# Spare products on TensorE during four layer norms and one routing

## The edit

`keep_warm(n, at)` issues n products of `ones_b` and `pick` (96 rows, 512 columns, bf16) into bank `at`; nothing reads them, and nothing is waited for or signalled. Twelve go into bank 6 behind the last product of the layer norms of FFN1, FFN2, ATTN3 and FFN3, ahead of the wait for `h`. In FFN3 there are 18 more behind the scoring, ahead of the wait for the choice, and 16 more behind the turned choice. The wait for FFN1's loads (`pick` is one of them) moves ahead of its norm.

```diff
--- before.py
+++ after.py
@@ -641,9 +641,15 @@
                             pe.wait_ge(sem("wT_ready"), 3)
                         variance(b - 1)
 
-            def stage_norm(s):
+            def keep_warm(n, at):
+
+                for _ in range(n):
+                    mm(bank(at), ones_b[0:KSTACK, :], pick[:, 0:TT, :])
+
+            def stage_norm(s, spare=0):
 
                 layer_norm(s)
+                keep_warm(spare, 6)
                 pe.wait_ge(ln_done, NB * s + NB)
 
 
@@ -965,8 +971,8 @@
                            t == 0 and row is None, t == NT - 1, skip_group_check=True)
                 m.then_inc(sem("route_scored"), 1)
 
-            stage_norm(FFN1)
             pe.wait_ge(sem("ffn1_loaded"), 16 * N_FFN1)
+            stage_norm(FFN1, 12)
             score_tokens(router1[:], E1, 0, router1_row)
 
             for b in range(NB):
@@ -1161,7 +1167,7 @@
             project_out(NB - 1)
 
 
-            stage_norm(FFN2)
+            stage_norm(FFN2, 12)
             pe.wait_ge(sem("ffn2_loaded"), 64)
             score_tokens(wg2[:], E2, 6)
             def up2(n):
@@ -1205,7 +1211,7 @@
                     down2(n - DOWN_LAG)
 
 
-            stage_norm(ATTN3)
+            stage_norm(ATTN3, 12)
             pe.wait_ge(sem("attn3_loaded"), 16 * 9)
             for b in range(NB):
                 mm(bank(b), w_3[:, W_IN, :], h[:, b, :]).then_inc(sem("proj3_done"), 1)
@@ -1223,14 +1229,16 @@
                 mm(bank((0, 1, 6, 7)[b]), w_3[:, W_OUT, :], st3[:, b, :]).then_inc(sem("batch_out"), 1)
 
 
-            stage_norm(FFN3)
+            stage_norm(FFN3, 12)
             pe.wait_ge(sem("ffn3_loaded"), 48)
             score_tokens(wT[:, WROUT3, 0:E3], E3, 0, router3_row)
+            keep_warm(18, 6)
             pe.wait_ge(sem("route_weights"), 2)
             for b in range(NB):
                 for t in range(TT):
                     m = mm(psum[0:E3, 1 + b, t * P:(t + 1) * P], chosen3[:, b * TT + t, :], eye_b[:], skip_group_check=True)
                 m.then_inc(sem("rows3_turned"), 1)
+            keep_warm(16, 6)
 
             def turn_out(b):
                 pe.wait_ge(x_ready, x_before(FFN3) + b + 1)
```

## The computation

```python
x = x + _L1_ffn_ref(_layernorm(x, axis=-1), ...)   # FFN1: 16 experts with a capacity, and a shared one
x = x + _L2_attn_ref(_layernorm(x, axis=-1), ...)  # ATTN2: state space
x = x + _L2_ffn_ref(_layernorm(x, axis=-1), ...)   # FFN2: 8 experts
x = x + _L3_attn_ref(_layernorm(x, axis=-1), ...)  # ATTN3: gated linear recurrence
x = x + _L3_ffn_ref(_layernorm(x, axis=-1), ...)   # FFN3: 8 experts

def _layernorm(x, axis=-1, eps=1e-05):
    m = jnp.mean(x, axis=axis, keepdims=True)
    v = jnp.var(x, axis=axis, keepdims=True)
    return (x - m) / jnp.sqrt(v + eps)

# FFN3, the last stage
logits = flat @ router_weight.T + router_bias
scores = jax.nn.softmax(logits, axis=-1)
_, topk_idx = jax.lax.top_k(scores, K)             # K = 2 of E = 8
y = jnp.einsum('th,ehk->tek', flat, weight) + bias[None]
sel = jnp.take_along_axis(y, topk_idx[:, :, None], axis=1)
out = sel.sum(axis=1).reshape(b, s, h)
```

## The kernel as it stood

| | before |
|---|---|
| median of 3 runs | 1224.28 us (1222.42 to 1224.61) |
| the profiled execution | 1232.39 us, span 1230.5 us |
| TensorE busy with products | 1045.3 us (85%) |
| VectorE busy | 624.9 us (51%) |
| ScalarE busy | 514.7 us (42%) |
| mean granted TensorE clock | 0.93 |
| the chain that ended last: TensorE | 61% |

### Its profile

The page is one execution under the profiler, slowest core; times in us unless marked ns, Lnnn a source line. Parts: engine busy times, 40 slices in busy tenths (PEclk is TensorE's granted clock), DMA queues, the critical chain, the costliest instruction groups (busy, mean ns, idle before and its releaser), DMA issues.

```text
span 1230.5 us, 11596 instructions
## 1 busy us (share of the span) xinstructions
PE 1045.3 (85%) x3653; PEld 455.9 (37%) x3688; DVE 624.9 (51%) x1117; ACT 514.7 (42%) x957; POOL 182.6 (15%) x160
## 2 busy tenths in 40 slices
PE   5898989899799999998891995867777999999568
PEld 3354454545222222222530662322223444443233
DVE  2213131332688878671240443579995555554445
ACT  4312121223157667677320443666654322224720
POOL 9000000000000000000055551056661000000000
PEclk9799999999789999999796997979999999999769
DMA  9600000003011212104001432000000211110022
GB/s 195 219 2 0 0 0 0 0 24 61 11 55 42 64 40 66 40 21 139 1 27 41 114 96 74 0 1 0 1 0 1 86 52 52 52 35 0 0 80 93
DMA packets 66198, 54.86 MB, mean 45 GB/s; under 512 B 18056, under 2 KB 58013, under 8 KB 66052
## 3 DMA queue, kind: packets, MB, share of 16 engines
q1 hardware_dynamic: 63844, 51.49, 15.1%
q0 software_dynamic: 2304, 2.76, 0.7%
HBM read 42.17 MB, written 13.77 MB: 45 GB/s over the span
## 4 chain that ended last, share of the span: by engine, by line
PE 61%; issue 14%; DVE 13%; ACT 7%; SPq 2%; DMA 2%; POOL 1%; DVEq 0%; ACTq 0%; POOLq 0%
PE psum L597 59%; ACT sb_scr L1261 5%; DVE sb_scr L1741 3%; DVE sb_scr L1995 2%; DVE sb_scr L2004 2%; ACT psum L1261 1%; DVE sb_small L1702 1%; PE psum L1048 1%; SPq L355 1%; PE psum L1030 1%; DVE sb_h L1605 0%; DVE sb_scr L1643 0%; DMA sb_down<-L_ffn_w_down 0%; DVE sb_scr L1642 0%; SPq L347 0%
## 5 line engine op out<-in xcount | busy, mean ns | idle before, releaser
L1261 ACT ACTIVATE sb_scr<-psum 128x512 f32<-128x512 f32 (+3 forms) x656 | 327.1, 538 | 472.7 <-PE psum L597 359.9
L597 PE MATMUL psum<-sb_h,sb_wide 128*128 128x512 f32 (+1 forms) x448 | 223.9, 607 | 1.3 <-DVE sb_scr L1672 1.3
L1741 DVE TENSOR_REDUCE sb_scr<-psum 128x2 f32<-128x1024 f32 x128 | 154.3, 1223 | 43.8 <-PE psum L597 43.2
L597 PE MATMUL psum<-sb_scr,sb_wide 128*128 128x512 f32 x256 | 129.7, 592 | 0.6 <-DVE sb_scr L2045 0.3
L597 PEld LDWEIGHTS psum<-sb_h,sb_wide 128*128 128x128 f32 x448 | 85.4, 196 | 96.3 <-issue 95.8
L565 POOL DMA_INDIRECT expert_in<-sb_scr x32 | 31.3, 979 | 589.0 <-DVE sb_scr L1890 579.5
L1685 DVE TENSOR_SCALAR sb_scr<-psum,sb_b 128x512 f32<-128x512 f32 x48 | 36.0, 751 | 152.9 <-PE psum L597 143.0
L597 PE MATMUL psum<-sb_kstack,sb_qstack 96*128 96x512 bf16 x256 | 100.9, 406 | 9.7 <-DVE sb_scr L1741 6.4
L1261 ACT ACTIVATE sb_scr<-psum,sb_b 128x512 f32<-128x512 f32 x60 | 40.8, 687 | 158.2 <-PE psum L597 153.6
L584 POOL TENSOR_TENSOR sb_scr<-sb_scr 128x512 f32<-128x512 f32 x64 | 81.1, 1269 | 104.1 <-ACT sb_scr L1261 104.1
L597 PE MATMUL psum<-sb_qstack,sb_kstack 128*128 128x512 bf16 x234 | 90.8, 393 | 3.6 <-ACT sb_scr L1261 2.2
(11 more groups left out here) (216 smaller groups left out, 1255.4 us busy)
## 6 DMA issues: line engine op xcount, KB each, us to landing
sb_scr<-weight_rows SPq DMA_DIRECT2D x32, 256.0 KB
sb_qstack<-q_bounce SPq DMA_DIRECT2D x48, 96.0 KB
sb_kstack<-k_bounce SPq DMA_DIRECT2D x144, 32.0 KB
sb_scr<-pick_rows SPq DMA_DIRECT2D x8, 512.0 KB
expert_in<-sb_scr SPq DMA_DIRECT2D x4, 645.0 KB, 6.9
sb_scr<-expert_in SPq DMA_DIRECT2D x8, 322.5 KB
expert_out<-sb_scr SPq DMA_DIRECT2D x4, 512.0 KB, 5.7
sb_wide<-L_ffn_W SPq DMA_DIRECT2D x2, 1024.0 KB, 7.0
```

The source lines that it names most:

```text
L597: return nc.tensor.matmul(out_, w, r, start=start, stop=stop, **kw)
L1261: return nc.scalar.activation(out_, in_, func, **kw)
L1741: v.reduce_max(headmax[:, g % 2, t:t + 2, j], banks, AX.X).then_inc(sem("maxed"), 1)
```

## Expected

TensorE was taken to wait at layer norms' ends for ScalarE and VectorE, then score tokens at half clock. Terms: -9 (scorings) + 1 (clock still falling) - 1 (last routing) + 1.7 (later norms) = -7.3 us, giving 1217 us, range 1212 to 1223.

## Measured

The edit hardly moved the run time (-0.39%).

Over 14 runs each, the kernel before has a median of 1224.33 us (1222.21 to 1227.44) and the changed kernel 1220.05 us (1216.29 to 1221.41). The ratio is 0.9961, 95% interval 0.9950 to 0.9972: 0.39% faster, by the medians 4.3 us.

What follows compares the result with a forecast made beforehand.

Steps and rivals of the forecast that it cites:

- each scoring shrinks from about 6.5 us to about 3.4: Token scoring of the routed feed-forwards: spares hold the clock through most of it, so 6.51 us becomes about 3.4.
- about 3 us saved in each of three scorings: Scoring in the three routed feed-forwards: about 3 us each, all on the path, 9 us together.
- the allowance of 1 us: Taken off the 9 us of the three scorings, because the clock will still fall in some of them.
- the 18 spares behind the last scoring fit into the wait of 4.89 us: Last feed-forward, behind the scoring: 18 spares at full clock take 3.9 us and fit into the 4.89 us gap.
- a warm choice and a warm start of the last expert products: Last feed-forward: turning the choice (1.87 us at half clock) and starting products warm saves up to 2 us, 1 counted.
- each norm ends 0.4 us later: Four norms: twelve spares take 2.5 to 2.6 us against a 2.17 us gap, 1.7 us lost in all.
- nothing is to be won before the recurrence: Norm before the linear recurrence: the clock stays at 1.00, so its 12 spares have nothing to win.
- The strongest way to the other side: Scoring's tiny products drop the clock despite spares; 18 spares take 7.7 us, kernel about 1231 us; chance of slower 0.06.

## Review

### Why the forecast of 1217 us had the right cause and a gain too large

The main cause of the gain: 12 products of 512 columns, put into TensorE's wait at the end of a layer norm, keep the granted clock at 1.00 (2.4 GHz) through most or all of the token scoring behind it, which otherwise runs mostly or wholly at 0.50 (1.2 GHz). With such spares in the norms of the three routed feed-forwards alone, the kernel took 1220.13 us against 1224.79 (ratio 0.9956, interval 0.9939 to 0.9973), as much as the whole change gained (0.9961). FFN1, FFN2 and FFN3 below are these three feed-forwards in their order. With products of 8 columns in all the same places, 84 for 12, which keep the engine busy nearly as long (2.33 us against 2.59), nothing was gained: 1.0001 (0.9982 to 1.0019), and FFN2's scoring took 6.53 us again instead of 3.64.

- **Forecast: each scoring shrinks from about 6.5 us to about 3.4.** Nearly held in FFN2 and FFN3, 1 us short in FFN1. They took 3.64 us in FFN2 and FFN3 (6.51 and 5.79 before) and 4.41 in FFN1 (6.85 before). From its router's first product to its end the scoring was 2.9 us shorter in FFN2, 3.0 in FFN1 and 2.2 in FFN3: there the clock had held for its first 1.2 us before too, so 3 us was too much to count. The Trainium skill, page "TensorE: Matmul & The Clock Gate", section "What's actually happening", says of the clock that "the default state is throttled, and activity releases the throttle"; what the wide spares did here agrees. Being busy on the profile was not enough in this case: TensorE was so for 4.00 of 4.00 us, in 606 to 610 us before, at a clock of 0.50, and the spares of 8 columns, which kept it busy too, left the clock to fall 0.5 us into FFN2's scoring, as without any.
- **Forecast: about 3 us saved in each of three scorings, all on the path, less 1 us because the clock would still fall somewhere.** This is the term that failed; the allowance of 1 us was too small. The clock still fell in all three, 2.7 us into FFN1's scoring and just behind the end of the two others. In FFN2 that cost little: its stage took 182.43 us in each trace with its wide spares and 185.53 or 185.54 in those without any that held the clock, 3.1 us saved. In FFN1 the scoring ended 2.8 us sooner after the start of the norm, but the clock was then at half over most of the shared expert's products, 6.06 us instead of 4.80, and the counting products stand behind those on TensorE. From the norm to the counting the gain was 1.5 us (25.15 or 25.16 against 26.62 to 26.65).
- **What was not forecast: part of even that may be lost again.** In the expert and state space stages behind, the three traces with wide spares in FFN1's norm took 261.1 to 261.3 us; three of those without them took 260.0 to 260.1. Counted from the first expert product, the clock came back after 5.3 to 5.6 us in the former and after 3.9 to 4.1 us in the latter. With those 12 spares alone the kernel was not measurably faster (1.0005, interval 0.9987 to 1.0023). Two other traces without them took 262.0 and 266.4 us, so this give-back is possible and not shown. The clock's falls also move in stages that nothing was done to. With spares in FFN1's norm alone it fell at the first products of the linear recurrence, which cost 1.7 us (40.57 us instead of 38.84). With those in FFN2's norm alone FFN3 took 66.08 us, against 64.29 before, so of 3.1 us won 1.8 went again in that trace. With one trace of each kernel it stays open how much of the shortfall is due to this.
- **Forecast: the 18 spares behind the last scoring fit into the wait of 4.89 us behind it, and a warm choice and a warm start of the last expert products are worth about 1 us.** The first half missed. The clock fell at 1166.9 us with the 18 under way, they took 5.67 us from start to start, and the choice was turned 5.5 us behind the scoring instead of 4.9. The second half is mixed: turning the choice took 1.06 us instead of 1.87, but the first expert products still met half clock and took 8.83 us, as before (8.74). Without the 18 and the 16 behind the turned choice they took 9.63, in a range of 8.74 to 9.95 over the traces with no wide spares in FFN3. On balance the last feed-forward took 62.88 and 63.14 us with the 34 spares and 63.18 us with the 12 alone, against 64.2 to 66.1 without: 1.1 to 3.2 us gained, about 2, nearly all of it by the 12.
- **Forecast: each norm ends 0.4 us later, and nothing is to be won before the recurrence.** Both a little off. A norm with 12 wide spares took 10.03 or 10.04 us instead of 9.77 or 9.78, 0.26 us more, so 1 us was lost in all four where 1.7 were counted. Before the recurrence the clock was 1.00 with and without spares in seven of the eight traces, but in the one with spares in FFN1's norm alone it fell there. Leaving out that norm's spares, with the 18 and the 16, cost nothing that can be seen (0.9956 against 0.9961).
- **The sum.** By stages, 1.5 (FFN1) + 3.1 (FFN2) + 2 (FFN3) - 0.15 (the recurrence, 39.00 us against 38.85) is about 6.5 us, and about 5.3 if the expert stage gives back 1.2. The medians say 4.3 us (interval of the ratio: 3.4 to 6.1 us), where 7.3 were forecast. The rest of the shortfall has no cause shown. The time of 1220.05 us lies inside the range of 1212 to 1223.
- **The strongest way to the other side**, that the scoring's tiny products let the clock fall in spite of the spares, was half true: it did fall, but 2.7 us after FFN1's scoring began, with 1.7 us of it left, and just behind the end of the two others. The 18 spares overran as this forecast had it, by 0.6 us and not by 2.8, since they ran only in part at half clock.

The spans of the two profiles differ by 11.7 us and would have credited the change with almost three times what it brought. 5.3 us of that lie in the expert and state space stages, where the profiled execution of the kernel before was unusually slow.

### What to carry to other kernels

Where TensorE waits and then has many tiny products on the critical path, a dozen wide products with nothing depending on them can hold its clock for those, and what they overrun of the wait is paid on the path (0.26 us here). Tiny products in their place did nothing here. Ask next what the clock's later fall will land on: here it moved from the scoring onto large products that the next step of the routing stood behind, which took back nearly half of one stage's gain (1.5 us left of 2.8). Spares for a wait are to be counted at half clock too: 18 that need 3.9 us at full clock took 5.7 and delayed the choice behind them by 0.6.

### What was not expected of the hardware

- A TensorE that the profile shows busy without a break can still lose its clock: behind 84 products of 8 columns in 2.25 us it fell 0.5 us into the scoring, behind 12 products of 512 columns in 2.75 us it fell 3.8 us after its start, just behind its end. Busy by stretch of the kernel with spares of 8 columns, seven for each wide one, in the last feed-forward, where TensorE was busy for 18.25 of 20.4 us at half clock:

```profile
1162.60:1164.00 1.40, 1.40 (x13) 1.40 (x13) 0.00 (x0) 0.00 (x0) 0.00 (x0) 1.00 0.00 0
1164.10:1184.50 20.40, 18.25 (x282) 14.54 (x283) 7.79 (x57) 3.92 (x8) 0.00 (x0) 0.50 0.26 84
```

- Products of 8 columns with weights loaded for each still pass at 84 in 2.33 us, 28 ns apart, against 216 ns for 512 columns.
- Executions of one kernel spread over 9 to 11 us (1219.18 to 1227.85 us in 31 runs, 1220.48 to 1231.37 in 21), so that parts worth 2 to 3 us could be read only from stage lengths in the traces, which repeat within 0.03 us where the clock behaves alike, and not from the times of ten runs each. Part of the spread arises ahead of every spare: the norm of FFN1 began 589.0 to 594.3 us into the span in the eight traces.
